# Another order of the operations in an attention kernel's slots, and in its opening stage

## What was changed

It gives other places to the attention's entries of WHEN and STEP, and another order to each engine's slot. In the opening stage GpSimd's constants come ahead of the first group's roots and the rows beside keys and queries are set once; VectorE takes the second and third groups' statistics and the first group's low parts ahead of the projection weights; TensorE's and ScalarE's helpers are split, so that keys, queries and values are placed one by one.

```diff
-    WHEN = {'copy_mix': (2, 2), 'turn_mix': (3, 2), 'copy_turned': (4, 0), 'project': (4, 2), 'attended': (4, 1), 'stats': (5, 1), 'roots': (5, 0), 'norm': (7, 0), 'turn_tokens': (8, 0), 'high': (8, 1), 'low': (8, 1), 'turn_max': (6, 1), 'row': (6, 2)}
-    STEP = {'state': 2, 'output': 3, 'gates': 3, 'cell': 3, 'tanh': 4, 'hidden': 5, 'inputs_o': 3, 'inputs_0': -3, 'inputs_1': -3}
+    WHEN = {'copy_mix': (2, 1), 'turn_mix': (3, 1), 'copy_turned': (4, 0), 'project': (4, 2), 'attended': (4, 0), 'stats': (5, 2), 'roots': (6, 1), 'norm': (8, 0), 'turn_tokens': (9, 2), 'high': (11, 1), 'low': (10, 1), 'turn_max': (6, 0), 'row': (6, 2)}
+    STEP = {'state': 2, 'output': 3, 'gates': 3, 'cell': 3, 'tanh': 5, 'hidden': 5, 'inputs_o': 3, 'o_gate': 5}
+    GATE_INPUTS = ((-3, 0, 28),)
...
# GpSimd, opening
-            token_roots(0)
...
+            pool.memset(queries[QK:P, :], 0.0)
+            pool.memset(keys[QK:P, :], ONE).then_inc(edge_rows, 1)
...
# VectorE, opening
-            stats(0)
-            projection_peaks()
-            shift(0)
-            projection_weights()
-            for t in range(-2, GROUPS + 2):
+            for t in range(-3, GROUPS + 4):
+                if 0 <= t + 2 < GROUPS:
+                    shift(t + 2)
                 if 0 <= t - 1 < GROUPS:
-                    store_projections(t - 1)
-                if 0 < t + 2 < GROUPS:
-                    shift(t + 2)
-                if 0 <= t + 1 < GROUPS:
-                    low_parts(t + 1)
+                    store_keys(t - 1)
                 if 0 <= t + 3 < GROUPS:
                     stats(t + 3)
                 if 0 <= t - 2 < GROUPS:
                     read_peak(0, t - 2)
-            maximum(0)
+                if 0 <= t + 1 < GROUPS:
+                    low_parts(t + 1)
+                if t == -1:
+                    projection_weights()
+                if t == 11:
+                    maximum(0)
+                if 0 <= t < GROUPS:
+                    store_values(t)
+                if t == -3:
+                    projection_peaks()
...
# VectorE, slot
-                tokens(u, c, 0)
                 for tile, k in peak_of(u, c):
                     read_peak(tile, k)
+                for n in step_at("cell", u, c):
+                    cell_state(first, n, kept_step(n))
+                tokens(u, c, 2)
                 tokens(u, c, 1)
                 for n in step_at("hidden", u, c):
                     first_hidden(n)
-                for n in step_at("cell", u, c):
-                    cell_state(first, n, kept_step(n))
-                tokens(u, c, 2)
+                tokens(u, c, 0)
...
# ScalarE, slot, behind the exponentials
+                for n in step_at("tanh", u, c):
+                    cell_tanh(first, n, kept_step(n))
+                tokens(u, c, 2)
+                for n in step_at("o_gate", u, c):
+                    output_gate(first, n)
                 tokens(u, c, 1)
-                for n in step_at("tanh", u, c):
-                    output_gate(first, n)
-                    cell_tanh(first, n, kept_step(n))
                 for n in step_at("gates", u, c):
                     gates(first, n, n // PER % 2)
-                tokens(u, c, 2)
...
# TensorE, slot
                 tokens(u, c, 0)
+                if c == CHUNKS - 1 and u + 1 < TILES:
+                    score(u + 1, 0)
                 if c + 1 < CHUNKS:
                     score(u, c + 1)
-                tokens(u, c, 1)
-                for tile, k in peak_of(u, c):
-                    peak(tile, k)
-                if c < MIX_LAG and 1 <= u:
-                    mix(u - 1, CHUNKS - MIX_LAG + c)
                 for n in step_at("inputs_o", u, c):
                     if n % PER == 0:
                         inputs_o(n // PER)
+                for tile, k in peak_of(u, c):
+                    peak(tile, k)
+                tokens(u, c, 2)
+                for t, which in inputs_at(u, c):
+                    inputs_ig(t, which)
+                for n in step_at("state", u, c):
+                    state_products(first, n, n // PER % 2)
+                tokens(u, c, 1)
+                if CHUNKS * u + c >= MIX_LAG:
+                    mix(*divmod(CHUNKS * u + c - MIX_LAG, CHUNKS))
                 for n in step_at("output", u, c):
                     output_products(first, n, n // PER % 2)
-                for n in step_at("state", u, c):
-                    state_products(first, n, n // PER % 2)
-                if c >= MIX_LAG:
-                    mix(u, c - MIX_LAG)
-                for j, part in enumerate(("inputs_0", "inputs_1")):
...
-                        inputs_ig(t, range(j * IG // 2, (j + 1) * IG // 2))
-                tokens(u, c, 2)
...
-                if c == CHUNKS - 1 and u + 1 < TILES:
-                    score(u + 1, 0)
```

More of the change, by code:

```diff
@@ L199, in step_at, with inputs_at @@
             return (n,) if odd == 0 and 0 <= n < KEPT else ()
+        def inputs_at(u, c):
+            found = []
+            for slot_of, begin, end in GATE_INPUTS:
+                t, odd = divmod(CHUNKS * (u - LAG) + c - slot_of, CHUNKS)
+                if odd == 0 and 0 <= t < TILES - 2:
+                    found.append((t, range(begin, end)))
+            return found
         def peak_of(u, c):
@@ L290, in token_roots @@
                 pool.wait_ge(g_rstd_ready, 2 * g + 2)
[L293 to L297, removed]
             def low_row(stacked, full, low_row, stacked_ready, done, g):
@@ L318, in _ @@
             pool.wait_ge(ident_ready, 5)
[L319 to L322, removed]
+            pool.memset(queries[QK:P, :], 0.0)
+            pool.memset(keys[QK:P, :], ONE).then_inc(edge_rows, 1)
+            pool.wait_ge(edge_rows, 1)
+            for t in range(-3, GROUPS):
                 if 0 <= t + 3 < GROUPS:
@@ L325, in _ @@
                 if 0 <= t < GROUPS:
-                    edge_of(t)
+                    low_row(queries, g_qf, 1, g_queries, g_queries_low, t)
+                if 0 <= t < GROUPS:
+                    low_row(keys, g_kf, 2, g_keys, g_keys_low, t)
             def span_roots():
@@ L550, in low_parts, with store_keys, store_values @@
                 last.then_inc(g_lo_done, 1)
-            def store_projections(g):
+            def store_keys(g):
                 dve.wait_ge(g_k_relu, g + 1)
                 V.tensor_copy(keys[0:QK, g * CH:(g + 1) * CH], g_kf[:, g % 2, :]).then_inc(g_keys, 1)
+            def store_values(g):
                 dve.wait_ge(g_v_proj, g + 1)
@@ L667, in first_hidden @@
                 moved = n == WARM - 1
+                dve.wait_ge(first.o_act, n + 1)
                 state = warm_h[:, :, :] if moved else h_all[:, :, n % L, :]
@@ L797, in high_parts @@
                 wait(act, g_k_proj, g - 1)
+                wait(act, g_q_proj, g - 1)
                 wait(act, g_v_proj, g - 1)
@@ L801, in high_parts, with relu_keys @@
                 last.then_inc(g_hi_done, 1)
-            def relu(g):
+            def relu_keys(g):
                 act.wait_ge(g_k_proj, g + 1)
@@ L806, in relu, with relu_queries @@
                 A.activation(g_kf[:, g % 2, :], k_ps[0:QK, :], ACT.Relu, bias=bqk[:, 1:2], scale=proj_by[0:QK, 1:2]).then_inc(g_k_relu, 1)
+            def relu_queries(g):
                 act.wait_ge(g_q_proj, g + 1)
@@ L829, in normalise @@
                 last.then_inc(g_normed, 1)
-            for t in range(-3, GROUPS + 1):
+            for t in range(-2, GROUPS):
                 if 0 <= t + 1 < GROUPS:
@@ L836, in _ @@
                 if 0 <= t < GROUPS:
-                    relu(t)
+                    relu_keys(t)
+                if 0 <= t < GROUPS:
+                    relu_queries(t)
             def row_of_max(u):
@@ L931, in _ @@
                 gates(first, KEPT - 1, (KEPT - 1) // PER % 2)
-            output_gate(first, KEPT - 1)
+            if STEP["o_gate"] > 3:
+                output_gate(first, KEPT - 1)
             cell_tanh(first, KEPT - 1, True)
@@ L991, in turn, with project_rows @@
                 last.then_inc(g_turned, 1)
-            def project(g):
+            def project_rows(g, W_hi, W_lo, ps, relu, done):
                 p = g % 2
@@ L996, in project, with project_keys, project_queries, project_values @@
                 pe.wait_ge(g_lo_done, g + 1)
[L997 to L1003, removed]
+                wait(pe, relu, g)
+                pairs = []
+                for c in range(KC):
+                    pairs += [(W_hi[:, c, :], g_hi[:, p, c, :]), (W_hi[:, c, :], g_lo[:, p, c, :]),
+                              (W_lo[:, c, :], g_hi[:, p, c, :])]
+                products(ps[0:QK, :], pairs).then_inc(done, 1)
+            def project_keys(g):
+                project_rows(g, Wk_hi, Wk_lo, k_ps, g_k_relu, g_k_proj)
+            def project_queries(g):
+                project_rows(g, Wq_hi, Wq_lo, q_ps, g_queries, g_q_proj)
+            def project_values(g):
+                p = g % 2
```

(39 more changed lines are left out.)

## The computation

```python
q, k, v = (relu(ln(x) @ W + b) for W, b in ((Wq, bq), (Wk, bk), (Wv, bv)))   # 4096 tokens a core, 256 -> 32
x = x + relu(softmax(q @ k.T) @ v @ Wo + bo)
t = ln(x)                                       # the gates' inputs: t @ U + b, in i, c, o
def step(h, c):
    c_new = h * c + sigmoid(xi + h @ V_i) * tanh(xg + h @ V_c)
    return sigmoid(xo + h @ V_o) * tanh(c_new), c_new
x = x + scan(step)                              # over the 4096 tokens
```

## The kernel as it stood

| what | value |
| --- | --- |
| time, median of 3 runs | 657.65 us (657.35 to 658.76) |
| the profiled execution | 658.81 us, span 656.9 us |
| spans of the cores | 651.4 to 656.9 us |
| PE busy | 547.6 us (83%) |
| DVE busy | 536.0 us (82%) |
| ACT busy | 451.4 us (69%) |
| POOL busy | 367.8 us (56%) |
| chain that ended last | PE 56%, ACT 23%, DVE 9%, issue 6% |

### Profiler output for the unedited kernel

One profiled execution on the slowest core, in us unless ns is written; L12 is line 12 of the kernel. 1 busy time (PEld: TensorE's weight loads), 2 busy tenths in 40 slices (PEclk: granted clock), 3 DMA queues, 4 the chain that ended last, 5 costly groups with the idle time before them and its releaser, 6 DMA issues.

```text
span 656.9 us, 25339 instructions; the slowest of 8 cores (651.4 to 656.9 us)
## 1 busy us (share of the span) xinstructions
PE 547.6 (83%) x10325; PEld 464.0 (71%) x10325; DVE 536.0 (82%) x1834; ACT 451.4 (69%) x1187; POOL 367.8 (56%) x418
## 2 busy tenths in 40 slices
PE   0588456789888988988898889888987899999994
PEld 0465134577777777777777777776776799999993
DVE  2788687688888888888888888888884689888886
ACT  1599265778887888788878887888788344444442
POOL 2288355777887788778877887787778000000000
PEclk9999665999999999999999999999999899999998
DMA  7900000000000000000000000000000021111111
GB/s 155 216 7 2 0 1 1 1 2 2 3 2 2 2 4 2 2 2 2 3 2 2 2 2 4 2 2 2 3 2 3 10 51 43 32 31 28 32 32 26
DMA packets 12808, 11.98 MB, mean 18 GB/s; under 512 B 2705, under 2 KB 12690, under 8 KB 12690
## 3 DMA queue, kind: packets, MB, share of 16 engines
q1 hardware_dynamic: 12258, 10.33, 7.0%
q10 hardware_dynamic: 432, 0.02, 0.0%
HBM read 6.15 MB, written 4.19 MB: 16 GB/s over the span
## 4 chain that ended last, share of the span: by engine, by line
PE 56%; ACT 23%; DVE 9%; issue 6%; POOL 1%; DVEq 0%; ACTq 0%; POOLq 0%
PE bank L1095 19%; ACT probs L850 8%; ACT probs_hi L848 7%; PE bank L1031 7%; PE bank L1116 6%; PE bank L1132 6%; PE bank L1016 6%; PE bank L1154 4%; PE bank L1042 3%; DVE chunk_max L513 3%; ACT g_n L827 2%; PE bank L1044 2%; ACT t_o L890 1%; ACT t_ig L875 1%; PE bank L1169 1%
## 5 line engine op out<-in xcount | busy, mean ns | idle before, releaser
L350 POOL TENSOR_TENSOR probs_lo<-probs,probs_hi 128x512 f16<-128x512 f32 x256 | 291.8, 1164 | 62.5 <-ACT probs L850 62.2
L513 DVE TENSOR_REDUCE chunk_max<-bank 128x1 f32<-128x512 f32 x256 | 175.4, 685 | 30.7 <-PE bank L1016 28.1
L848 ACT ACTIVATE probs_hi<-bank 128x512 f16<-128x512 f32 x256 | 161.8, 632 | 13.8 <-PE bank L1031 12.9
L850 ACT ACTIVATE probs<-bank 128x512 f32<-128x512 f32 x256 | 163.8, 640 | 0.0
L1031 PE MATMUL bank<-queries,keys 128*128 128x128 f16 x1024 | 103.9, 226 | 35.5 <-ACT probs L850 34.3
L1095 PE MATMUL bank<-l_hi,U_lo 128*128 128x128 f16 x672 | 131.4, 219 | 0.0
L1095 PE MATMUL bank<-l_lo,U_hi 128*128 128x128 f16 x672 | 130.0, 219 | 0.0
L1095 PE MATMUL bank<-l_hi,U_hi 128*128 128x128 f16 x672 | 129.9, 219 | 0.0
L1016 PE MATMUL bank<-keys,queries 128*128 128x512 f16 x256 | 102.8, 401 | 18.3 <-DVE chunk_max L513 17.7
L1031 PEld LDWEIGHTS bank<-queries,keys 128*128 128x128 f16 x1024 | 67.0, 101 | 56.4 <-ACT probs L850 53.2
L1042 PE MATMUL bank<-vals,probs_hi 128*128 128x66 f16 x1024 | 95.2, 194 | 13.4 <-POOL probs_lo L350 12.9
(11 more groups left out here) (200 smaller groups left out, 1465.7 us busy)
## 6 DMA issues: line engine op xcount, KB each, us to landing
x_all<-in_x_dram SPq DMA_DIRECT2D x16, 256.0 KB, 8.3
out_dram<-y_out SPq DMA_DIRECT2D x64, 64.0 KB, 2.1
V_raw<-in_L_ffn_V_i_dram SPq DMA_DIRECT2D x1, 256.0 KB, 7.7
U_raw<-in_L_ffn_U_i_dram SPq DMA_DIRECT2D x1, 256.0 KB, 7.7
V_raw<-in_L_ffn_V_c_dram SPq DMA_DIRECT2D x1, 256.0 KB, 6.8
U_raw<-in_L_ffn_U_c_dram SPq DMA_DIRECT2D x1, 256.0 KB, 7.0
V_raw<-in_L_ffn_V_o_dram SPq DMA_DIRECT2D x1, 256.0 KB, 5.7
U_raw<-in_L_ffn_U_o_dram SPq DMA_DIRECT2D x1, 256.0 KB, 6.0
```

The costliest lines, as they stand in the source:

```text
L350: pool.tensor_tensor(probs_lo[:, k % PARTS, :], probs[:, k % FULL, :], probs_hi[:, k % PARTS, :], ALU.subtract).then_inc(low_done, 1)
L513: V.tensor_reduce(chunk_max[:, c:c + 1], (peak_ps if u else first_peak_ps)[:, :], AX.X, ALU.max).then_inc(peak_read, 1)
L848: A.activation(probs_hi[:, k % PARTS, :], score_ps[k % 2][:, :], ACT.Exp, bias=LN_SHIFT, scale=score_scale)
L850: A.activation(probs[:, k % FULL, :], score_ps[k % 2][:, :], ACT.Exp, bias=LN_SHIFT, scale=score_scale).then_inc(exp_done, 1)
```

## Timing with the edit

Run time went down by 4.4%.

| | before | after |
| --- | --- | --- |
| time, median | 657.67 us (657.35 to 658.76) | 629.59 us (627.43 to 631.47) |
| ratio | | 0.9563, 95% interval 0.9538 to 0.9588 |
| the profiled execution | 658.81 us, span 656.9 us | 628.63 us, span 626.8 us |
| spans of the cores | 651.4 to 656.9 us | 624.8 to 626.8 us |

The account below looks back on a forecast made before the run. The prediction took ScalarE to set the pace in the steady attention. From 657.65 us it took 26 us for the tiles and 2 us for the opening, giving 630, raised to 634 us for returning waits; range 617 to 655 us.

Parts of the forecast that it names:

- three waits of 2.4 us: Steady attention tile: ScalarE idles 0.53 us for the turned maximum, 0.69 for the norm's shift, 1.18 for the turned mix.
- 0.9 us a tile: Steady attention: net gain per tile, 1.5 us of ScalarE's waits removed less 0.6 us given back.
- 26 us for the 29 tiles with scan steps: Attention tiles that carry steps: the net 0.9 us a tile, over 29 tiles, saves 26 us.
- 2 us for the opening: Opening stage: second group's statistics no longer start behind the weights, later groups follow earlier; counted as 2 us saved.
- another 4 us for waits that would come back: Whole kernel: some waits return in other forms, so the summed 630 us was raised to 634 us.
- Behind the attention, where nothing was counted: Steps after the attention: said to be untouched by the change, so no gain was counted there.
- The norm's wait of 0.69 us vanishes: Steady tile: the norm gets a whole slot more behind the statistics, so ScalarE's 0.69 us wait should vanish.
- Half of the maximum's wait of 0.53 us goes: Steady tile: maximum turned ahead of its slot's scores, but TensorE still late behind 28 gate-input products; half of 0.53 us.
- 0.6 of the 1.18 us go: Steady tile: mix turned ahead of weighted sum and output products, but needs a bank freed just before; 0.6 us saved.
- 0.6 us come back: Steady tile: tanh, output gate and hidden state share a slot right ahead of state products; TensorE waits 0.6 us.
- The strongest way to the other side: Attention: VectorE stalls at low parts, TensorE waits for a reduction; 1.4 us a tile, about 670 us; slower overall 0.19.
- ScalarE sets the pace: Steady attention: ScalarE limits the 13.15 us tile and idles only in three waits, 2.4 us together.

## Review

### Why the prediction was right, and where its terms were not

The prediction said 634 us, between 617 and 655 us; 629.6 us was measured. It read the tile of 13.15 us as ScalarE's work and three waits of 2.4 us, counted 0.9 us a tile and 26 us for the 29 tiles with scan steps, and 2 us for the opening. Measured: 0.85 us in the steady tiles, 26 us over those tiles, and 2.5 us in the opening. The total was then raised by another 4 us for waits that would come back; nothing came back beyond the sum, and that is the difference. The 26 us came out by luck: the waits fell by about half of what was counted, and the loss that was to be paid for it was not there (the points below). Behind the attention, where nothing was counted, the profiled execution gained another 1.5 us.

The main cause of the measured time: TensorE and ScalarE take turns in holding each other up, and the new places remove 0.8 us of waiting from every tile at unchanged work. ScalarE's idle time in ten tiles fell from 24.3 to 16.1 us and TensorE's from 15.6 to 6.1 us, while the ten tiles shrank from 131.5 to 123.0 us. Of these, TensorE waited 11.8 us for exponentials before and 3.0 us after, and ScalarE 17.7 and 14.6 us for TensorE's turns of the mix and the maximum. The largest single loss comes with the norm and its roots: put back alone in the changed kernel, in front of statistics that now come later, they made it 662.3 us, all of the gain and more. The earlier turn of the mix is next (645.4 us without it), then the first scores of the next tile (637 us without them). These losses, about 32, 16 and 7 us, add up to twice the gain, so they are no shares of it: each holds only with the others in place. Built up from the other side, in the kernel before, the later norm with spaced high and low parts gave 1.3% (650.7 us), and with the earlier turn and the output products behind the weighted sum 2.3% (643.1 us), of 4.4% in all. Two other readings are out. VectorE's busy time fell too (113.6 to 106.0 us in ten tiles), but with the norm and roots put back it was 105.5 us and the tiles were 13.37 us long, longer than before the change. And GpSimd, which holds 43% of the chain of the kernel after, waits there 27.1 of 200 us for ScalarE.

Point by point:

- *The norm's wait of 0.69 us vanishes, with a slot more behind the statistics.* The way was right; 0.20 us were left. The reason given was only half of it. What mattered as much was GpSimd: with norm and roots at the old places in the changed kernel it stood idle 1.94 us for the statistics, took seven low parts one behind the other, and TensorE waited 9.6 us for low parts in 200 us. The Trainium skill (PSUM — Partial Sum Buffer, "Engine vs sequencer instructions") calls the queues of ScalarE, VectorE and GpSimd strict FIFO; this trace agrees, with those 1.94 us in which GpSimd took no low part, though the exponentials for the next one had ended before them.
- *Half of the maximum's wait of 0.53 us goes, as its turn is moved ahead of the scores of its slot.* Wrong in sign, and the step that failed: it grew to 0.74 us. ScalarE, freed of other waits, came earlier to a TensorE that was not freed as much; with the turn of the mix put last again, ScalarE was held up there (0.64 to 1.16 us) and waited only 0.34 us for the maximum.
- *0.6 of the 1.18 us go for which ScalarE waits for the turned mix.* 0.54 us went, and turning the mix last again brought the tile from 12.30 to 12.83 us.
- *0.6 us come back, as TensorE's wait for a hidden state that shares its slot with the tanh and the output gate.* None came in the steady tiles: TensorE's waits over ten of them name exponentials and the peak's reduction only. This term failed too. The three waits fell by 0.82 us and not by 1.5, and nothing was given back: two errors of about 0.6 us met in the sum of 0.9.
- *The strongest way to the other side: low parts that wait for high ones and hold up what is behind them on VectorE.* In the changed kernel VectorE does wait there, 0.43 us a tile, with only the maximum and a peak behind it, and TensorE shows no wait in ten tiles that it would explain: its 0.2 us a tile for a peak's reduction stand in another slot. But the mechanism is real: in the kernel before, with the later norm and the parts one slot later, the low parts stood ahead of a hidden state, TensorE waited 0.31 us for it, and the kernel took 664.2 us. With the parts one slot further on it took 650.7 us.
- *The opening gives 2 us, as the second group's statistics no longer stand behind the projection weights.* They start at 14.10 us in place of 19.36, and the new opening alone gave 2.5 us (ratio 0.9963, interval 0.9931 to 0.9994).

The reading "a tile is ScalarE's 10.7 us plus its waits" holds in every kernel run here, from 12.30 to 13.40 us, within 0.3 us. It is bookkeeping, though, and not yet a cause, and that ScalarE sets the pace was too simple: after the change TensorE is busy for 116.9 of the 123.0 us of ten tiles, ScalarE for 107.0. With half of the gate inputs moved behind the turned maximum, that wait of 0.74 us went to nothing, 0.55 us came up at the gates, and the kernel took 629.6 us, as before the move. A wait in a stretch in which TensorE has no gap is TensorE's time seen from ScalarE. The Trainium skill (Perfetto Trace Analysis, "Optimization Strategy") advises to find the gaps of the engine that is being optimized and what blocks it there; in that run the engine that ended ScalarE's gap had none of its own, and closing the gap gained nothing.

What stays open: which of the other moves (gate inputs ahead of the weighted sum, places of cell, hidden state and output gate, roots and statistics among VectorE's) hold the 2% that the later norm and the earlier turn don't give in the old slots. The first scores are part of it.

### What to carry to other kernels

List, over one steady period, the idle time of every engine on the chain and what ended each piece; two runs here suggest that a wait is worth closing only where the engine that ended it was itself idle or waiting. The wait for the maximum, ended by a TensorE without a gap, gave nothing when it was removed; the wait for the norm, ended by a GpSimd that itself waited for VectorE, cost 32 us when it came back. When an operation is moved to another slot, look at what stands behind it in its queue, and don't let an instruction that waits for another engine stand ahead of one that a third engine needs: here one slot's difference for the high and low parts was worth 13 us. The parts of such a change should not be judged one by one: the later norm, which cost most when it was taken back out, made the old kernel 1% slower by itself.

### What was not expected of the hardware

- VectorE was busy 28 us less (536.0 to 508.2 us) for the same 1,834 instructions. Two of its operations in a tile last until GpSimd's subtraction beside them ends. In the kernel before, the last step of the maximum, for one column, took 487 ns on average. The one in the first fence ended at 395.17 us, and GpSimd's operation in the second fence at 395.15:

```profile
394.68 0.49 DVE L524 SCALAR_TENSOR_TENSOR max_cols<-neg_max,max_hi 128x1 f32<-128x1 f32 x1
```

```profile
393.99 1.16 POOL L350 TENSOR_TENSOR probs_lo<-probs,probs_hi 128x512 f16<-128x512 f32 x1
```

  After, the same step takes 195 ns on average. One of a tile's two products of the gates, with two operands in SBUF as well, still ends just behind GpSimd's operation (307.15 and 306.99 us; VectorE, then GpSimd):

```profile
306.50 0.65 DVE L622 SCALAR_TENSOR_TENSOR bank<-t_ig 128x128 f32<-128x128 f32 x1
```

```profile
305.83 1.16 POOL L355 TENSOR_TENSOR probs_lo<-probs,probs_hi 128x512 f16<-128x512 f32 x1
```

  The Trainium skill (SBUF — State Buffer, "SBUF: two separate sides") says that a VectorE operation with two SBUF inputs and a GpSimd operation that reads SBUF take one pair of ports in turn, each for its whole length; these ends, 0.02 and 0.16 us behind GpSimd's, fit that. By the means of these two operations (487 to 195 ns, once a tile, and 522 to 459 ns, twice) they make 0.42 of the 0.76 us by which VectorE's busy time in a tile fell. No run here took the two apart, and the rest of the 28 us is open.
- Setting the 32 rows beside the keys and the queries once costs GpSimd 3.51 us for 4096 columns of each, in place of eight pairs of 0.52 us. It ends at 10.9 us, 1.1 us behind the first statistics (9.8 us), and cost the first roots about as much: they begin at 10.99 us in place of 9.69. The weights arrive at 12.1 us, so nothing waited for it.
